# Two of seven products summed in PSUM by TensorE, in a Winograd-form product of 2 x 2 blocks

## The edit

Product 2 is accumulated by TensorE onto the bank of product 1, and product 3 onto the bank of product 5. The order of the products is 1, 6, 2, 7, 5, 4, 3 instead of 1, 2, 6, 7, 5, 4, 3. A block takes five banks, not seven. Quarter 11 is read straight from bank 1, by ScalarE (stages one and two) or VectorE (stage three); quarter 12 is u2 + the bank of 5 with 3 on it; u4 is gone. Product 2 starts after ScalarE has copied bank 1, product 3 after quarter 22 has been read from bank 5. In block 0 only product 1, not 2, is begun ahead of the last attention rows. In the last block the early parts for row blocks 14 and 15 change places.

```diff
-    ORDER_P = (1, 2, 6, 7, 5, 4, 3)
+    ORDER_P = (1, 6, 2, 7, 5, 4, 3)
+    OWN = (1, 6, 7, 5, 4)
+    ONTO = {2: 1, 3: 5}
...
+                if k == 3:
+                    te.wait_ge(v_c[22], n + 1)
+                elif k == 2:
+                    te.wait_ge(a_u1, n + 1)
...
-                                    (ac[p][0][:, m, :], ac[p][1][:, m, :]), t + p == 0, t + p == 4)
+                                    (ac[p][0][:, m, :], ac[p][1][:, m, :]),
+                                    t + p == 0 and not onto, t + p == 4, onto)
...
                 product(0, 1, (0, 1, 2))
-                product(0, 2, (0, 1, 2))
...
-        def u4(n):
-            ve.wait_ge(v_u[3], n + 1)
-            add_up(SN[1], SN[1], bank(n, 5), v_u[4])
...
+            if c == 11:
+                if s == 2:
+                    ve.wait_ge(pe_m[2], n + 1)
+                    ve.wait_ge(ld_r[g % NROW], 16 * (g // NROW + 1))
+                    ve.tensor_tensor(rr, rr, bank(n, 1), op=ALU.mult).then_inc(v_rm, 1)
+                return
...
+                if n == 23:
+                    ve.wait_ge(v_u[2], 24)
+                    ve.wait_ge(v_rm, 29)
+                    early(15, 1, SN[1])
                 u3(n)
+                quarter(b, k + 1)
                 if n == 23:
-                    ve.wait_ge(v_u[3], 24)
                     early(14, 0, SN[2])
                     ve.wait_ge(g_add, 29)
                     ve.bn_stats(BN[:, 0:6], X1[15 % NROW][:, 0:512])
-                quarter(b, k + 1)
-                u4(n)
...
         late(14, 0, bank(23, 4)).then_inc(v_last, 1)
-        early(15, 1, SN[1])
...
-            sc.wait_ge(v_c[11 + 10 * i + j], n + 1)
-            t = OUT[o % 3]
+            t = src = OUT[o % 3]
+            if i == j == 0:
+                sc.wait_ge(pe_m[2], n + 1)
...
+                src = bank(n, 1)
+            else:
+                sc.wait_ge(v_c[11 + 10 * i + j], n + 1)
```

More of the change, by code:

```diff
@@ L172, in build_program @@
     v_ut, v_w, v_mx, v_ac = sem("v_ut"), sem("v_w"), sem("v_mx"), sem("v_ac")
-    v_c = {k: sem(f"v_c{k}") for k in (11, 22, 21, 12)}
-    v_u = {k: sem(f"v_u{k}") for k in (2, 3, 4)}
+    v_c = {k: sem(f"v_c{k}") for k in (22, 21, 12)}
+    v_u = {k: sem(f"v_u{k}") for k in (2, 3)}
     v_last = sem("v_last")
@@ L353, in build_program @@
     PROD = {1: (2, 0), 2: (0, 1), 3: (6, 2), 4: (1, 6), 5: (3, 3), 6: (4, 4), 7: (5, 5)}
-    ORDER_P = (1, 2, 6, 7, 5, 4, 3)
+    ORDER_P = (1, 6, 2, 7, 5, 4, 3)
+    OWN = (1, 6, 7, 5, 4)
+    ONTO = {2: 1, 3: 5}
     QUARTERS = [(i, j, u) for u in range(2) for i, j in ((0, 0), (1, 1), (1, 0), (0, 1))]
     BANKS = (0, 1, 2, 3, 6, 7)
-    BANKS8 = (4, 5, 2, 3, 6, 7, 0, 1)
+    BANKS8 = (7, 4, 5, 0, 1, 2, 3, 6)
     def bank(n, k):
-        t = 7 * n + ORDER_P.index(k)
-        return PS[BANKS[t % 6] if t < 14 else BANKS8[(t - 14) % 8]]
+        t = 5 * n + OWN.index(ONTO[k] if k in ONTO else k)
+        return PS[BANKS[t % 6] if t < 11 else BANKS8[(t - 11) % 8]]
     def kept(wait, n):
@@ L373, in product_read @@
         if k == 1:
-            wait(a_u1, n + 1)
-        elif k in (6, 7, 5):
-            wait(v_u[{6: 2, 7: 3, 5: 4}[k]], n + 1)
+            o = 8 * (n // 2) + 4 * (n % 2)
+            if o < 32:
+                wait(a_re, o + 1)
+            elif o < 64:
+                wait(a_sig, o - 31)
+            else:
+                wait(v_rm, o - 63)
+        elif k in (6, 7):
+            wait(v_u[{6: 2, 7: 3}[k]], n + 1)
         else:
-            wait(v_c[{2: 11, 4: 21, 3: 12}[k]], n + 1)
+            wait(v_c[{4: 21, 5: 12}[k]], n + 1)
     def summed(g):
@@ L733, in tensor_program, with triple @@
     def tensor_program(te):
[L734 to L738, removed]
+        def triple(out, a, b, at_first, at_last, onto=False):
+            te.matmul(out, a[0], b[0], start=at_first, stop=False, skip_group_check=onto)
+            te.matmul(out, a[0], b[1], start=False, stop=False, skip_group_check=onto)
+            return te.matmul(out, a[1], b[0], start=False, stop=at_last, skip_group_check=onto)
         def staged(n):
@@ L831, in product @@
             m, w = PROD[k]
-            turn = 7 * n + ORDER_P.index(k)
+            onto = k in ONTO
+            turn = None if onto else 5 * n + OWN.index(k)
             ps = bank(n, k)
@@ L840, in product @@
                     te.wait_ge(ld_wg, 32 * 2)
-                if turn < 4:
+                if k == 3:
+                    te.wait_ge(v_c[22], n + 1)
+                elif k == 2:
+                    te.wait_ge(a_u1, n + 1)
+                elif turn < 4:
                     te.wait_ge(a_exp, 40)
@@ L844, in product @@
                     te.wait_ge(v_z, 16)
-                elif turn in (14, 15):
+                elif turn in (12, 13):
                     te.wait_ge(a_xt, 32)
                 else:
-                    old = turn - (6 if turn < 14 else 8)
-                    product_read(te.wait_ge, old // 7, ORDER_P[old % 7])
+                    old = turn - (6 if turn < 12 else 8)
+                    product_read(te.wait_ge, old // 5, OWN[old % 5])
             ac = AC[b % 2]
@@ L852, in product @@
                 for p in parts:
-                    if k in (1, 2) and u == 0 and t == 0:
+                    if k == 1 and u == 0 and t == 0:
                         te.wait_ge(v_ac, 8 * b + 2 * p + 1)
@@ L861, in product @@
                         mm = triple(ps, (ac[p][0][:, m, c], ac[p][1][:, m, c]),
-                                    (W[s][w][:, 0, p, :], W[s][w][:, 1, p, :]), p == 0, p == 3)
+                                    (W[s][w][:, 0, p, :], W[s][w][:, 1, p, :]), p == 0 and not onto, p == 3, onto)
             if 3 in parts:
@@ L915, in tensor_program @@
                 for k in ORDER_P:
-                    product(2 * b + u, k, (3,) if b == u == 0 and k in (1, 2) else (0, 1, 2, 3))
+                    product(2 * b + u, k, (3,) if b == u == 0 and k == 1 else (0, 1, 2, 3))
                     if b == 0 and u == 0 and k == 5:
@@ L1167, in quarter @@
             c = 11 + 10 * i + j
+            g = 4 * (b - 8) + 2 * u + 1 - i
+            rr = RR[g % NROW][:, j * 512:(j + 1) * 512]
+            if c == 11:
[4 more added lines that the diff above has]
+                return
             if o == 1:
@@ L1173, in quarter @@
                 ve.wait_ge(v_rm, o - 66)
[L1174 to L1179, removed]
+            ve.wait_ge(pe_m[{22: 5, 21: 4, 12: 3}[c]], n + 1)
+            ve.wait_ge(v_u[{22: 3, 21: 3, 12: 2}[c]], n + 1)
+            add_up(OUT[o % 3], SN[{22: 2, 21: 2, 12: 1}[c]], bank(n, {22: 5, 21: 4, 12: 3}[c]), v_c[c])
             if s == 2:
-                g = 4 * (b - 8) + 2 * u + 1 - i
-                rr = RR[g % NROW][:, j * 512:(j + 1) * 512]
                 ve.wait_ge(ld_r[g % NROW], 16 * (g // NROW + 1))
@@ L1236, in vector_program @@
         x1 = X1[15 % NROW]
-        ve.wait_ge(v_u[4], 24)
         ve.wait_ge(pe_m[4], 24)
         late(14, 0, bank(23, 4)).then_inc(v_last, 1)
-        early(15, 1, SN[1])
         ve.wait_ge(pe_m[3], 24)
@@ L1447, in finish @@
             n, o = 2 * b + u, 8 * b + k
-            sc.wait_ge(v_c[11 + 10 * i + j], n + 1)
-            t = OUT[o % 3]
+            t = src = OUT[o % 3]
+            if i == j == 0:
+                sc.wait_ge(pe_m[2], n + 1)
+                if o == 0:
+                    sc.wait_ge(v_pt, 40)
+                elif o >= 3:
+                    sc.wait_ge(st_o[o % 3], 16 * (o // 3))
+                src = bank(n, 1)
+            else:
+                sc.wait_ge(v_c[11 + 10 * i + j], n + 1)
             if b < 4:
-                sc.activation(out=t, in_=t, func=AF.Relu).then_inc(a_re, 1)
+                sc.activation(out=t, in_=src, func=AF.Relu).then_inc(a_re, 1)
                 sc.wait_ge(a_re, o + 1)
@@ L1454, in finish @@
             elif b < 8:
-                sc.activation(out=t, in_=t, func=AF.Sigmoid).then_inc(a_sig, 1)
+                sc.activation(out=t, in_=src, func=AF.Sigmoid).then_inc(a_sig, 1)
         def stats(m):
```

## What the kernel has to compute

```python
x = layernorm(x + (x + softmax(causal(x @ K.T)) @ V))   # K, V = x @ W.T, one head of 1024
xr, xk = mu * x + (1 - mu) * x_prev                      # for mu_r and mu_k
k = square(relu(xk @ W_k.T))
y = layernorm(x + sigmoid(xr @ W_r.T) * (k @ W_v.T))     # per core 2048 x 1024, weights 1024 x 1024
```

## Where the time went without the edit

| what | value |
|---|---|
| median of 3 runs | 1155.55 us (1155.26 to 1156.59) |
| the profiled execution | 1155.7 us, span of its slowest core 1154.1 us |
| TensorE busy | 1141.4 us, 99% of the span |
| VectorE, ScalarE, GpSimd busy | 609.5, 447.9, 279.7 us |
| granted TensorE clock | 0.997 to 0.998 on all cores |

### One profiled run, no edit

How to read it: one execution, slowest core, us unless ns; L and a number is a source line. 1 busy time by engine, 2 the same in 40 slices (tenths; PEclk the granted TensorE clock), 3 DMA queues, 4 the chain that set the end, 5 groups by cost and what they waited for, 6 DMA issues and landing times.

```text
span 1154.1 us, 18363 instructions; the slowest of 8 cores (1151.5 to 1154.1 us)
## 1 busy us (share of the span) xinstructions
PE 1141.4 (99%) x6143; PEld 599.4 (52%) x6143; DVE 609.5 (53%) x907; ACT 447.9 (39%) x737; POOL 279.7 (24%) x354
## 2 busy tenths in 40 slices
PE   9999999999999999999999999999999999999996
PEld 3444444444444455454454557888874444444442
DVE  4556455642353233454323467776666665576864
ACT  4444233331232021222211334666564452346664
POOL 0000000000000011122111235532333334279882
PEclk9999999999999999999999999999999999999998
DMA  7555366662253161476656665776446654677662
GB/s 186 152 169 186 89 200 201 201 174 101 77 162 96 21 114 57 118 176 157 148 121 170 178 183 152 226 210 195 139 130 184 190 175 127 176 226 216 241 222 89
DMA packets 141932, 182.77 MB, mean 158 GB/s; under 512 B 44048, under 2 KB 95504, under 8 KB 141840
## 3 DMA queue, kind: packets, MB, share of 16 engines
q1 hardware_dynamic: 134512, 155.92, 47.3%
q0 software_dynamic: 7328, 25.69, 7.5%
HBM read 108.18 MB, written 64.49 MB: 150 GB/s over the span
## 4 chain that ended last, share of the span: by engine, by line
PE 91%; POOL 3%; DVE 2%; DMA 2%; issue 1%; ACT 0%; DVEq 0%; POOLq 0%; SPq 0%; ACTq 0%
PE ps L736 25%; PE ps L737 25%; PE ps L738 25%; PE ps L904 3%; PE ps L903 3%; PE ps L905 3%; PE ps L906 3%; PE ps L902 3%; PE ps L907 3%; DMA TP<-ka 1%; PE ps L825 1%; POOL X L684 1%; POOL SU L669 1%; POOL SU L670 1%; DMA STG<-x 0%
## 5 line engine op out<-in xcount | busy, mean ns | idle before, releaser
L669 POOL TENSOR_TENSOR SU<-TP 128x256 f32<-128x256 f32 x48 | 42.5, 885 | 181.2 <-DVE TP L1084 135.9
L1143 DVE TENSOR_TENSOR OUT<-SN,ps 128x512 f32<-128x512 f32 x94 | 64.0, 681 | 35.8 <-PE ps L738 34.7
L637 POOL DMA_DIRECT2D Z<-xtok x16 | 8.9, 555 | 289.2 <-PE ps L738 288.3
L1143 DVE TENSOR_TENSOR SN<-SN,ps 128x512 f32<-128x512 f32 x72 | 49.2, 683 | 36.6 <-PE ps L738 35.7
L706 POOL DMA_DIRECT2D x1t<-XTS x32 | 24.5, 767 | 173.7 <-ACT XTS L1349 172.9
L1333 ACT ACTIVATE PROB<-ps,NEGM 128x512 f32<-128x512 f32 (+3 forms) x36 | 22.6, 633 | 102.8 <-DVE NEGM L1036 102.8
L1349 ACT COPY XTS<-ps 128x512 f32<-128x512 f32 x32 | 18.4, 585 | 111.4 <-PE ps L825 111.4
L1068 DVE SCALAR_TENSOR_TENSOR Z<-ps,RZ,Z 128x512 f32<-128x512 f32 x16 | 12.0, 749 | 73.8 <-PE ps L907 71.7
L1455 ACT ACTIVATE OUT<-OUT 128x512 f32<-128x512 f32 x32 | 20.1, 628 | 62.7 <-DVE OUT L1143 62.7
L670 POOL TENSOR_TENSOR SU<-TP 128x256 f32<-128x256 f32 x48 | 42.1, 877 | 6.9
L684 POOL TENSOR_TENSOR X<-X,RR 128x512 f32<-128x512 f32 x30 | 40.8, 1373 | 11.1 <-DVE RR L1185 11.0
(11 more groups left out here) (449 smaller groups left out, 3502.4 us busy)
## 6 DMA issues: line engine op xcount, KB each, us to landing
STG<-x1t SPq DMA_DIRECT2D x64, 256.5 KB, 5.0
STG<-x SPq DMA_DIRECT2D x56, 256.0 KB, 5.5
WA<-wc SPq DMA_DIRECT2D x28, 512.0 KB, 6.9
Z<-xtok POOLq DMA_DIRECT2D x16, 512.0 KB, 4.7
x<-Z POOLq DMA_DIRECT2D x16, 512.0 KB, 4.9
x1t<-XTS POOLq DMA_DIRECT2D x32, 256.0 KB, 2.8
ka<-OUT SPq DMA_DIRECT2D x32, 256.0 KB, 3.3
r<-OUT SPq DMA_DIRECT2D x32, 256.0 KB, 3.0
```

What stands on the lines that cost most here:

```text
L669: step(gp.tensor_tensor(s1, a21, a22, op=ALU.add))
L1143: ve.tensor_tensor(out, a, ps, op=ALU.add).then_inc(count, 1)
```

## A guess before measuring

The prediction took TensorE, busy for 99% of the span, to bound the kernel. Late copies in the first and last stages and the end, 4.9 + 5.9 + 0.8, near 11 us, gave 1166.0 us, range 1160.0 to 1171.0 us.

## On the chip

Run time went up by 1.7%.

The changed kernel took 1175.1 us (median of four executions, 1173.0 to 1177.5 us), against 1155.6 us (five executions, 1155.1 to 1156.6 us). Executions with a lower granted clock on some cores, two of the changed kernel (1205.3 and 1398.7 us) and one of the kernel before (1374.4 us), are left out. The ratio to the kernel before is 1.0169, 95% interval 1.0148 to 1.0189: slower by 19.5 us (17 to 22 us). The profiled execution took 1173.0 us.

What follows compares the result with a forecast made beforehand.

Steps and rivals of the forecast that it cites:

- block 1: copy: In block 1, product 2 waits for ScalarE's copy of product 1's bank, ending at 735.6 us: TensorE stands 4.9 us.
- block 17: copy: In block 17 the second product would end near 1022.0 us, the copy it waits for at 1027.2 us.
- blocks 18 to 21: copy: Two blocks behind block 17, 1058.3 against 1064.7 us: 6.4 us in all, less about 0.5 us of a swallowed wait.
- the longer end: At the end, row block 14's last add comes an estimated 1 us later, behind quarter 22; 0.8 us in the sum.
- The later copies stay where they were: Old copy times kept against a late TensorE: blocks 2 to 7 find copies in time; last-stage lag 6.4 us in all.
- Product 3's wait should be free: In each block, product 3's new wait for quarter 22 costs nothing, because product 4 covers it.
- The way to the other side: VectorE's 48 dropped operations let the copies run ahead, no wait shows, the shorter end gives 1154.8 us; faster 0.04.

## Afterwards

### Why the prediction was right on the way and too small on the size

The prediction was slower, 1166.0 us, in a range of 1160 to 1171 us. The kernel took 1175.1 us, above that range: the way was right, and the loss of 19.5 us is nearly twice the 10.4 us by which 1166.0 lies above the 1155.6 us before. (The terms of its sum, 4.9 and 5.9 us for late copies and 0.8 us for the end, add to 11.6 us; it took them as near 11.)

The main cause is the one it named: TensorE, which has no idle time to spare, now waits before product 2 until ScalarE has copied product 1's bank, and ScalarE makes that copy only after casts that wait for GpSimd. This is shown from both sides. With the copy moved ahead of those casts and all else of the change kept, the kernel took 1161.5 us, and 13.4 of the 19.5 us were gone. With that wait alone put into the kernel before, it took 1176.5 us.

The table has what the slowest core of the profiled run lost (core 1, 1151.5 us before and 1171.5 us after), each a gap between matmul starts less their usual spacing. Blocks are the 2 x 2 products, n = 0 to 23, the last stage being 16 to 23. The forecast was read from core 0, the slowest before (1154.1 us); from slowest core to slowest core that execution lost 17.4 us, so the nearness of 20.0 to 19.5 us is chance.

| where | forecast, us | measured, us |
|---|---|---|
| ahead of the last attention rows | not seen | 2.0 |
| block 0: copy; quarter 22 before product 3 | not seen; 0 | 0.7; 1.15 |
| block 1: copy | 4.9 | 2.1 |
| block 17: copy | 5.2 | 5.25 |
| half clock behind that wait | not seen | 1.7 |
| blocks 18 to 21: copy | 1.2, less 0.5 | 3.75 |
| the longer end | 0.8 | 1.7 |
| a wait for weights at the start, not of the change | | 1.2 |

The measured column adds to 19.6 us, of 20.0 us. Of the 8 us by which it exceeds 11.6 us, the largest part is the 3.05 us more in blocks 18 to 21.

- **The later copies stay where they were: this step failed.** The prediction laid the old copy times against TensorE's new place, so that once TensorE was late by the largest lag, 6.4 us, the later blocks would wait no more. But the copies moved too. They had been 18.2 to 18.3 us apart on core 1 from block 18 to block 21; now they were 19.0 to 20.1 us apart, and TensorE needs 18.13 us for a block, so blocks 19, 20 and 21 each lost 0.9 to 1.9 us more, 3.75 us in all where the forecast had 0.7. The copy, products 2, 7 and 5, quarter 22 of the block's result, its multiplication by r (the sigmoid product), GpSimd's add, GpSimd's next sums, ScalarE's casts and the next copy form a ring. With the wait alone put into the kernel before, GpSimd stood up to 0.9 us for VectorE's multiplications on seven of the eight cores. In the changed kernel core 1 did so, ahead of these copies, in block 17 only (0.74 us); in the turn of 19.05 us before block 20 the multiplication was done 0.9 us before GpSimd came to it, and the extra time went into GpSimd's add, 2.27 us instead of 1.27, beside VectorE's work. What slowed that add is argued from the overlap, not shown by a run. With the copy made first the copies behind block 18 came 18.16 us apart on the slowest core, and TensorE waited for none of them.
- **The clock: a term put at nothing.** Behind a wait of 5 us the matmuls started 0.43 us apart instead of 0.216, at half clock, for 3.6 us: 1.7 us more, which the sum lacked. On the core that did not stand in block 17 the granted clock stayed at 1.00.
- **"Product 3's wait should be free": failed in block 0 only.** There VectorE came to quarter 22 late, and TensorE stood 1.0 us by the profile's waits; no later block waited for it.
- **The end: right mechanism, wrong size.** Row block 14's last add did move behind the rest, by 1.7 us against the last matmul, not 1. One of VectorE's adds there took 1.57 us, not 0.69, while GpSimd was adding too. The late add holds up the end through GpSimd, which makes row block 14's norm ahead of row block 15's. With the copy first and the old order at the end put back, the kernel took 1159.2 us, and the end 9.8 us from the last matmul's start, instead of 11.6 us.
- **What was left out.** The diff begins one product, not two, ahead of the last attention rows. That alone, in the kernel before, cost a ratio of 1.0014 (1.0005 to 1.0024), some 1.6 us, with TensorE standing up to 2.0 us.
- **Block 1 lost less than forecast**, 2.1 and not 4.9 us. TensorE came to it some 5 us late already, by the waits ahead of it (2.0, 0.7, 1.15 and 1.2 us in the table), but the copy came 1.9 us later too (735.27 against 733.37 us on that core before).
- **Block 17's near match, 5.25 against 5.2 us, is in part luck.** The copy there hangs on keys that a transfer brings. Core 0, which the forecast was read from, waited 3.6 us by the profile's waits, core 1 5.1 us and core 5 not at all; before, core 1's copy had not been late (19.7 us after block 16's, on core 0 24.9 us).

The way to the other side, that VectorE's 48 dropped operations let the copies run ahead, did not happen: ScalarE waited for GpSimd's sums and, ahead of block 17, both waited for the keys, and VectorE's 28 us less of work did not bring these sooner. In block 17 the copy came 19.4 to 24.5 us after that of block 16 by core, and before the change 19.7 to 24.9 us. Before, the banks between product and reader hid that spread, but for 0.5 us of waiting on one core; after, it goes straight into the time, which is that of the slowest core.

With the copy first, 6.1 us of the loss stay. The end (1.8 us) and the product not begun (some 1.6 us) were each changed in a run of their own; the wait for quarter 22 in block 0 (1.15 us) and the waits for the copy that were left (0.8 to 1.8 us) are read from traces alone.

### What to carry to other kernels

Where one engine sets the time, a new wait on it is costed by when the awaited operation ends in the old trace, block by block and core by core, and by what is queued ahead of it on its own engine. Then it has to be asked whether that operation hangs on the work that the wait delays: if so, what one turn of that ring takes beyond the engine's own time per block is paid again and again. The old trace did not show it here: its copies were 18.2 us apart, and 19.0 us once TensorE waited for them. Where a bank is to be read sooner, the reader should come first in its engine's program; here this one move took back two thirds of the loss, but not all, so that the old kernel remained the faster.

### What the hardware showed that was not expected

With the wait alone added to the kernel before, waits of 2.4 us that came in every second block were each followed by a lower granted clock (0.72 over 6 us, 0.79 over 8 us). The 1.9 us wait of block 19 in the changed kernel was followed by full spacing at once, but so was a wait of 2.8 us in its block 17 on core 3 (granted clock 1.00 from 1027 to 1033 us). So a wait can cost more than its length, and its length alone did not tell here whether it would. No run here isolates how much of the 13.4 us that the late copies cost is the clock's; on the one core worked out above it is 1.7 us.
